# Image attention of a fused embedding kernel: value projections placed among the keys, weights spread a unit earlier, token sums moved to GpSimd

### What does this kernel compute?

```python
s = conv_stride                                   # 4
x = features.reshape(b, c, h, s, w, s)
reduce_feats = x.mean((3, 5)).reshape(b, c, hw).transpose(0, 2, 1)
unf = x.transpose(0, 1, 2, 4, 3, 5).reshape(b, c, hw, n).transpose(0, 2, 3, 1)
q = _ln(reduce_feats, ln_q_w, ln_q_b) @ Wq.T      # layer norm over the channels, then 8 heads of 8
kv = _ln(unf, ln_kv_w, ln_kv_b) @ Wkv.T
k, v = (kv[0], kv[1])
attn = jax.nn.softmax(jnp.einsum('bhpd,bhpnd->bhpn', q * scale, k), axis=-1)
aggre = jnp.einsum('bhpn,bhpnd->bhpd', attn, v)
return reduce_feats + aggre @ proj_w.T + proj_b
```

### Which lines change?

On TensorE the projections of keys 2 and 3 come first in the body, then the output projection, values 0 and 1, the scores, and then values 2 and 3 amid the spreads of the second half. The spreads of the first half (`spread(g, 0, ...)`) move from the start of the next body to the end of the unit's own. The statistics of the next unit change places: the sums of the squares start before the query is centred, the mean goes to `p_w` instead of `p_stat`. ScalarE follows that order, scales the window sums by 1/16 in place (`averaged`), and GpSimd adds the projected output to them (`tokens_made`), which VectorE did in one operation with the scaling (`token_done`). The clamp of the variance becomes a maximum of two tensors, one a broadcast column of zeros (`none`). GpSimd makes `w_lo` before `q_norm`. Lines of the diff without a change around them are left out.

```diff
-             ("center4", 64), ("mask4", 128), ("byte_pos", 1), ("eps", 1), ("tiny", 1),
+             ("center4", 64), ("mask4", 128), ("byte_pos", 1), ("none", 1), ("eps", 1), ("tiny", 1),
...
-        agg = sb("agg", [P, 2, WH])
...
+        agg = sb("agg", [P, 2, WH])
...
-                 "weight_done hi_done parts_done v_ready wide_ready wide_copied wv_done reduced proj_ready out_biased token_done fill_go")
+                 "weight_done hi_done parts_done v_ready wide_ready wide_copied wv_done reduced proj_ready out_biased averaged tokens_made fill_go")
...
-                    def spread(both, smp):
+                    def spread(unit, both, smp):
...
-                        wait(pe, s["wide_copied"], 4 * (g - 1) + 2 * both + smp)
+                        wait(pe, s["wide_copied"], 4 * unit + 2 * both + smp)
...
-                    if prev:
-                        pe.wait_ge(s["parts_done"], g)
-                        spread(0, 0)
+                    if cur:
+                        for p in (2, 3):
+                            pe.wait_ge(s["qk_done"], 4 * g + p - 1)
+                            project(p_kv[p % 2], n.wk, u, p, "k_ready")
...
-                    if cur:
-                        pe.wait_ge(s["qk_done"], 4 * g + 1)
-                        project(p_kv[0], n.wk, u, 2, "k_ready")
-                    if prev:
-                        spread(0, 1)
-                    if cur:
-                        pe.wait_ge(s["qk_done"], 4 * g + 2)
-                        project(p_kv[1], n.wk, u, 3, "k_ready")
...
-                        spread(1, 0)
+                        pe.wait_ge(s["wv_done"], 4 * (g - 1) + 1)
+                        project(p_kv[0], n.wv, uv, 2, "v_ready")
+                        spread(g - 1, 1, 0)
+                    if nxt:
+                        wait(pe, s["scored"], g + 1)
+                        square_sums(0)
+                    if prev:
+                        spread(g - 1, 1, 1)
...
+                    if prev:
+                        pe.wait_ge(s["wv_done"], 4 * (g - 1) + 2)
+                        project(p_kv[1], n.wv, uv, 3, "v_ready")
+                    if nxt:
...
-                        pe.wait_ge(x_in[un], 16 * (i_n + 1))
-                        wait(pe, s["scored"], g + 1)
+                        wait(pe, s["wide_copied"], 4 * g)
+                        wait(pe, s["mean_sq_done"], g + 1)
...
-                                last = mm(p_stat[32 * p:32 * p + 32, :], mean32[:, 32 * par:32 * par + 32], window_order(xs[:, un, chunk(p, par)]),
+                                last = mm(p_w[32 * p:32 * p + 32, 0:CHUNK], mean32[:, 32 * par:32 * par + 32], window_order(xs[:, un, chunk(p, par)]),
...
-                    if prev:
-                        spread(1, 1)
-                        pe.wait_ge(s["wv_done"], 4 * (g - 1) + 1)
-                        project(p_kv[0], n.wv, uv, 2, "v_ready")
-                    if nxt:
-                        pe.wait_ge(s["mean_sq_done"], g + 2)
-                        square_sums(0)
-                    if prev:
-                        pe.wait_ge(s["wv_done"], 4 * (g - 1) + 2)
-                        project(p_kv[1], n.wv, uv, 3, "v_ready")
-                    if nxt:
-                        pe.wait_ge(s["q_normed"], g + 2)
-                        mm(p_q[:, first_cols], n.wq[:, :], q_norm[:, :], start=True, stop=True).then_inc(s["q_ready"], 1)
+                        square_sums(1)
...
-                        square_sums(1)
+                        pe.wait_ge(s["q_normed"], g + 2)
+                        mm(p_q[:, first_cols], n.wq[:, :], q_norm[:, :], start=True, stop=True).then_inc(s["q_ready"], 1)
+                    if cur:
+                        pe.wait_ge(s["parts_done"], g + 1)
+                        if nxt:
+                            pe.wait_ge(s["mean_sq_done"], g + 2)
+                        spread(g, 0, 0)
+                    if nxt:
...
+                    if cur:
+                        spread(g, 0, 1)
...
-                    def widen(both, smp):
+                    def widen(unit, both, smp):
...
-                        act.wait_ge(s["wide_ready"], 4 * (g - 1) + 2 * both + smp + 1)
-                        wait(act, s["reduced"], 4 * (g - 2) + 2 * both + 2)
+                        act.wait_ge(s["wide_ready"], 4 * unit + 2 * both + smp + 1)
+                        wait(act, s["reduced"], 4 * (unit - 1) + 2 * both + 2)
...
-                    if prev:
-                        widen(0, 0)
-                    if out:
-                        act.wait_ge(s["proj_ready"], g - 1)
-                        wait(act, s["token_done"], g - 2)
-                        A(out_b[:, :], p_q[:, second_cols], ACT.Identity, bias=n.pb[:, :]).then_inc(s["out_biased"], 1)
-                    if prev:
-                        widen(0, 1)
...
-                        act.wait_ge(s["cent_ready"], g + 2)
-                        wait(act, s["q_normed"], g + 1)
-                        A(q_cent[:, :], p_q[:, first_cols], ACT.Copy, scale=1.0 / WIN)
-                        A(q_square[:, :], p_q[:, first_cols], ACT.Square, scale=1.0 / WIN).then_inc(s["cent_copied"], 1)
+                    if out:
+                        act.wait_ge(s["proj_ready"], g - 1)
+                        wait(act, s["tokens_made"], g - 2)
+                        A(out_b[:, :], p_q[:, second_cols], ACT.Identity, bias=n.pb[:, :]).then_inc(s["out_biased"], 1)
...
-                        widen(1, 0)
+                        widen(g - 1, 1, 0)
...
-                    if nxt:
-                        act.wait_ge(s["mean_ready"], g + 2)
-                        wait(act, s["var_done"], g + 1)
-                        A(mean_sq[:, :], p_stat[:, :], ACT.Square).then_inc(s["mean_sq_done"], 1)
...
-                        widen(1, 1)
+                        widen(g - 1, 1, 1)
...
-                        act.wait_ge(s["q_var_ready"], g + 2)
-                        A(q_square[:, :], p_q[:, second_cols], ACT.Ln, bias=K("eps")).then_inc(s["q_log_done"], 1)
-                        act.wait_ge(s["q_log_done"], g + 2)
-                        A(q_square[:, :], q_square[:, :], ACT.Exp, scale=-0.5).then_inc(s["q_rstd_done"], 1)
+                        act.wait_ge(s["cent_ready"], g + 2)
+                        wait(act, s["q_normed"], g + 1)
+                        A(q_cent[:, :], p_q[:, first_cols], ACT.Copy, scale=1.0 / WIN)
+                        A(q_square[:, :], p_q[:, first_cols], ACT.Square, scale=1.0 / WIN).then_inc(s["cent_copied"], 1)
+                        A(sums[:, un, :], sums[:, un, :], ACT.Copy, scale=1.0 / WIN).then_inc(s["averaged"], 1)
+                        square(1)
...
-                        square(1)
+                        act.wait_ge(s["mean_ready"], g + 2)
+                        wait(act, s["var_done"], g + 1)
+                        A(mean_sq[:, :], p_w[:, 0:CHUNK], ACT.Square).then_inc(s["mean_sq_done"], 1)
+                        act.wait_ge(s["q_var_ready"], g + 2)
+                        A(q_square[:, :], p_q[:, second_cols], ACT.Ln, bias=K("eps")).then_inc(s["q_log_done"], 1)
+                        act.wait_ge(s["q_log_done"], g + 2)
+                        A(q_square[:, :], q_square[:, :], ACT.Exp, scale=-0.5).then_inc(s["q_rstd_done"], 1)
...
+                    if cur:
+                        widen(g, 0, 0)
+                        widen(g, 0, 1)
+                    if nxt:
...
-                    if out:
-                        dve.wait_ge(s["out_biased"], g - 1)
-                        V.scalar_tensor_tensor(n.tokens[:, 4 * i + u - 2, 0:IMG_T], sums[:, (u + 2) % 4, :], 1.0 / WIN,
-                                               out_b[:, :], ALU.mult, ALU.add).then_inc(s["token_done"], 1)
...
-                        V.tensor_scalar(var[:, :], var[:, :], 0.0, None, ALU.max).then_inc(s["var_clamped"], 1)
+                        V.tensor_tensor(var[:, :], var[:, :], K("none").broadcast_to([P, CHUNK]), ALU.max).then_inc(s["var_clamped"], 1)
...
-                        wait(pool, s["token_done"], g - 2)
+                        wait(pool, s["tokens_made"], g - 2)
...
+                    if out:
+                        pool.wait_ge(s["averaged"], g - 1)
+                        pool.wait_ge(s["out_biased"], g - 1)
+                        G.tensor_tensor(n.tokens[:, 4 * i + u - 2, 0:IMG_T], sums[:, (u + 2) % 4, :], out_b[:, :], ALU.add).then_inc(s["tokens_made"], 1)
...
-                    if nxt:
-                        pool.wait_ge(s["q_rstd_done"], g + 2)
-                        wait(pool, s["q_ready"], g + 1)
-                        G.tensor_tensor(q_norm[:, :], q_cent[:, :], q_square[:, :], ALU.mult).then_inc(s["q_normed"], 1)
...
+                    if nxt:
+                        pool.wait_ge(s["q_rstd_done"], g + 2)
+                        wait(pool, s["q_ready"], g + 1)
```

(7 more changed lines are left out.)

### What does the profiler show before the change?

One profiled execution on the slowest core, in us unless ns is written; L12 is line 12 of the kernel. 1 busy time (PEld: TensorE's weight loads), 2 busy tenths in 40 slices (PEclk: granted clock), 3 DMA queues, 4 the chain that ended last, 5 costly groups with the idle time before them and its releaser, 6 DMA issues. The chain is left out here.

```text
span 2016.9 us, 42253 instructions
## 1 busy us (share of the span) xinstructions
PE 1680.1 (83%) x12394; PEld 1007.3 (50%) x12395; DVE 1493.2 (74%) x4270; ACT 1120.3 (56%) x1836; POOL 1061.1 (53%) x1228
## 2 busy tenths in 40 slices
PE   4888748899899899899578988888872899999997
PEld 2555522222222222222156766666751778888886
DVE  5999937989888998898537777767772556666664
ACT  2888845556556555655366666656651344444443
POOL 0000036656656656655003666656666477777776
PEclk9888879999999999999789999999985999999999
DMA  7555711322222322221200000000001322222221
GB/s 166 133 130 128 216 42 42 126 85 97 111 83 83 125 83 97 111 83 43 42 1 5 30 28 30 27 25 29 28 31 35 65 65 61 67 70 71 68 61 31
DMA packets 117622, 143.92 MB, mean 71 GB/s; under 512 B 16462, under 2 KB 103361, under 8 KB 113296
## 3 DMA queue, kind: packets, MB, share of 16 engines
q1 hardware_dynamic: 101136, 123.34, 21.6%
q0 software_dynamic: 16384, 19.37, 3.0%
HBM read 101.69 MB, written 45.09 MB: 73 GB/s over the span
## 5 line engine op out<-in xcount | busy, mean ns | idle before, releaser
L1784 POOL DMA_INDIRECT out_h<-y,x_rows x320 | 315.0, 984 | 140.7 <-issue 93.3
L1013 POOL TENSOR_TENSOR tree<-xs 128x1024 f32<-128x1024 f32 x64 | 155.4, 2428 | 255.0 <-POOLq L75 252.5
L1729 ACT ACTIVATE act<-p_h 128x512 f32<-128x512 f32 x160 | 95.6, 597 | 249.9 <-PE p_h L1687 249.9
L1529 POOL DMA_INDIRECT pages<-rows,place_i x192 | 194.9, 1015 | 67.6 <-issue 67.3
L1761 DVE SCALAR_TENSOR_TENSOR hid<-p_h,x_rows,act 128x128 f32<-128x128 f32 x640 | 180.2, 344 | 37.2 <-ACT act L1729 31.9
L1711 PE MATMUL p_y<-w,hid_t 128*128 x1280 | 177.0, 279 | 20.8 <-issue 19.4
L741 PE MATMUL p_kv<-xs,wk 64*64 64x512 f32 x1024 | 153.0, 668 | 48.4 <-DVE qk L952 48.3
L937 DVE TENSOR_TENSOR w_wide<-p_kv,w_wide 128x1024 f32<-128x1024 f32 x128 | 155.8, 1221 | 37.5 <-ACT w_wide L866 25.6
L1687 PE MATMUL p_h<-w,xt 128*128 x1280 | 169.9, 274 | 12.5 <-DVE hid L1761 9.4
L952 DVE TENSOR_TENSOR qk<-p_kv,qs 128x1024 f32<-128x1024 f32 x128 | 153.3, 1217 | 34.4 <-PE p_kv L741 34.4
L1711 PEld LDWEIGHTS p_y<-w,hid_t 128*128 128x128 f32 x1280 | 155.5, 190 | 38.9 <-issue 38.6
(11 more groups left out here) (288 smaller groups left out, 4079.7 us busy)
## 6 DMA issues: line engine op xcount, KB each, us to landing
xs<-in_x SPq DMA_DIRECT2D x32, 2048.0 KB, 8.1
pages<-pad SPq DMA_DIRECT2D x16, 1320.0 KB, 9.2
x_rows<-pages SPq DMA_DIRECT2D x160, 132.0 KB
out_h<-y,x_rows POOLq DMA_INDIRECT x320, 2.1
ids<-in_ids SPq DMA_DIRECT2D x16, 256.0 KB, 5.4
pos<-in_pos SPq DMA_DIRECT2D x16, 256.0 KB, 3.4
pages<-rows,place_i POOLq DMA_INDIRECT x192, 2.3
raw<-in_w SPq DMA_DIRECT2D x4, 512.0 KB, 8.3
```

Of the source, the lines that this page charges most:

```text
L1013: G.tensor_tensor(tree1[:, :].rearrange("p (y rowx) -> p y rowx", rowx=128), halves[:, rows, 0, :], halves[:, rows, 1, :], ALU.add).then_i ...
L1529: G.indirect_dma_start(out=n.pages, out_offset=bass.IndirectOffsetOnAxis(ap=place_i[:, (u - 8) % 4, r:r + 1], axis=0), in_=rows[:, (u - 8) ...
L1784: nc.gpsimd.indirect_dma_start(out=out_rows, out_offset=bass.IndirectOffsetOnAxis(ap=rows[:, uo, j, ROW_NO:ROW_NO + 1], axis=0), in_=y[:, ...
```

### What were the times without the change?

| | before |
|---|---|
| time, median of 3 runs | 2019.71 us (2014.19 to 2027.62) |
| profiled execution, its time / its span | 2019.63 us / 2016.9 us |
| busy over the whole span: TensorE, VectorE, ScalarE, GpSimd | 83%, 74%, 56%, 53% |
| stretch 600 to 800 us: TensorE, VectorE, ScalarE, GpSimd busy | 180.55, 179.99, 117.17, 121.45 us |
| one undisturbed unit, distance between its starts on VectorE (603.52 to 624.42 us) | 20.9 us |
| granted TensorE clock in 400 to 600, 600 to 800, 800 to 986 us | 0.94, 0.97, 0.95 |
| ScalarE, mean of one in 400 to 986 us: widening / square of half a unit | 1027 / 1901 ns |
| Exp of the scores / w_hi / square of the mean | 642 / 618 / 598 ns |
| Ln and Exp of the query variance / the two query copies / copy to qs | 492 and 457 / 387 and 381 / 460 ns |

### What did the forecast say?

VectorE was taken to set the pace of 32 image units, with the serial query path limiting the new unit to about 20.0 us; 0.9 to 1.0 us saved over 31 units, 29 us, gave 1991 us, range 1966 to 2016.

### Faster or slower?

The kernel now needs 1.5% less time.

The changed kernel takes 1988.89 us (median of 4 runs, 1987.5 to 1991.01) against 2016.95 us before (4 runs, 2012.66 to 2027.62): a ratio of 0.9854, 95% interval 0.9812 to 0.9896, or 28 us less. The profiled span fell from 2016.9 to 1987.4 us.

The account below looks back on a forecast made before the run.

Parts of the forecast that it names:

- Taking the token off VectorE: Image units: removing the token operation, 0.71 us, from VectorE shortens the distance between starts by about 0.65 us a unit.
- VectorE's sum of work sets the pace: 32 image units: VectorE sets the 21.4 us pace, its starts following one another but for about 1.6 us of waits.
- The clamp as a maximum of two tensors: VectorE in each image unit: max as a two-tensor form takes 0.68 instead of 0.88 us, about 0.15 us gained.
- The serial path: End of maximum's subtraction through ScalarE, GpSimd and TensorE: about 8.8 us on top of 11.1; VectorE waits some 0.7 us.
- The estimate of a unit: Image units: about 20.0 us each, including some 0.7 us of VectorE waiting for queries; 0.9 to 1.0 us saved.
- The waits of VectorE: Image units: 0.85 us wait for widened weights goes; about 0.45 us stays ahead of first values and third key product each.
- Half-clock stretches unchanged: Whole kernel: stretches at the lower granted clock stay as before, so they add no gain or loss.

### Why the number was right and half of its reasons were not

**The main cause.** The kernel is 28 us faster for two reasons of unequal size, both from the new order of the work and neither from the moved work (token, scaling, form of the clamp). The larger one is TensorE's clock. Before, TensorE paused in every unit for about 1.5 us, waiting for VectorE's first product of queries and keys, and behind 14 of these pauses the granted clock fell to 1.2 GHz for a few us, which made that unit 21.5 to 22.5 instead of 20.87 us. Over the 31 distances between units this is 31 x (21.42 - 20.87) = 17 us. The new order has the spread of the weights and a key projection where the pause began and leaves at most 1.1 us; the clock stays at 2.4 GHz (granted 1.00 instead of 0.94 and 0.97). With nothing but that pause filled by repeated matmuls, the old kernel went from 2019.5 to 2001.3 us, 18 us. The smaller one is the unit itself. The 29 inner distances take 20.66 instead of the undisturbed 20.87 us, 6 us in all: VectorE's waits for keys and widened weights shrink from 1.6 to 0.6 us a unit and the token's 0.65 us is gone, but the clamp takes 2.38 instead of 0.90 us, both medians (20.87 - 1.0 - 0.65 + 1.5 = 20.7). The first and the last distance, where the pipeline fills and drains, give another 4 us (38.1 us together, against twice 20.87). The new order without the moved work gives 1975.8 us; the moved work without the new order 2022.3 us against 2020.9, no difference.

**Taking the token off VectorE, counted at 0.65 us a unit: wrong.** It gave nothing. In the new order, with the token put back on VectorE, the kernel took 1987.95 us, not the 2009 us that the count implies; in the old order the whole moved work changed the time by 0.1% (2022.3 against 2020.9 us). The step that failed is that VectorE's sum of work sets the pace. In both orders VectorE's clamp of the variance, ahead of the first product of queries and keys, meets a GpSimd addition of the pixel tree, and it ends a fixed 0.3 us (one tensor) or 0.55 us (two tensors) after that addition. Work removed ahead of it makes the clamp longer by as much: 1.80 us with the token on VectorE, 2.33 us without. The meeting stands in the kernel before as well, where the addition ends at 616.41 and the clamp at 616.69 us:

```profile
615.13 1.28 POOL L1017 TENSOR_TENSOR tree<-tree 128x512 f32<-128x512 f32 x1
...
615.79 0.90 DVE L992 TENSOR_SCALAR score<-score 128x512 f32<-128x512 f32 x1
```

**The clamp as a maximum of two tensors, counted at 0.68 us and 0.15 us of gain: wrong by 1.65 us a unit.** It took 2.33 us. The cause is not the form but the company: the first tree addition (2.36 us, both operands in SBUF) starts about 0.5 us before it. With the one-tensor form put back the clamp still took 2.05 us and the kernel 1982.7 us. With the tree held back until the clamp is done, the same instruction took 0.69 us and the kernel 1954.5 us. The Trainium skill, page "SBUF — State Buffer", section "SBUF: two separate sides", says that VectorE and GpSimd share a pair of ports as an exclusive lock, taken by whichever instruction starts first, if VectorE's has two SBUF inputs or runs in a two-port mode, and that the other "fully blocks". This trace agrees: a clamp of 2.48 us ends 0.56 us after an addition that began before it. The hint stood in the profile of before, where the same clamp on one shape took 426 to 1474 ns, median 899 (durations min/median/max, first and last start):

```profile
L992 DVE TENSOR_SCALAR score<-score x32: 426/899/1474, 295.4 to 957.2; 128x512 f32<-128x512 f32 x32
```

**The serial path: right in kind, wrong in its end.** The forecast had a path from the maximum's subtraction through Exp, widening, query copies, square, w_hi, Ln, Exp and q_norm to the query copy, 8.8 us, and VectorE waiting 0.7 us for the queries. In the changed kernel VectorE hardly ever waits for them (0.2 us in 560 us), because the path leaves at q_norm, the product of the centred query with its scale on GpSimd, for the tree addition behind it, and then the clamp: q_norm starts at 619.94, the addition at 620.62, the clamp ends at 623.53, while the query copy is written by 622.0. With the tree held back, the wait for the queries appears, 0.39 us, and the unit is 19.4 us; the path from the end of the subtraction to the first product of the next unit is then 8.5 us, behind 10.9 us from the unit's own first product, against 8.8 and 11.1 us in the forecast. The estimate of a unit, 20.0 us, was therefore 0.6 us over what the kernel gives without the meeting, and 0.66 us under what the changed kernel took (20.66 us).

**The waits of VectorE: mostly right.** The forecast took away the 0.85 us of waiting for the widened weights and kept 0.45 us ahead of the first values and as much ahead of the third key product. The 0.85 us is gone. Ahead of the first values 0.41 us remain (forecast 0.45); ahead of the third key product 0.17 us (forecast 0.45).

**Half-clock stretches unchanged: wrong by some 16 us in the other direction.** The forecast left the stretches at the lower clock as they were, so the difference between mean and undisturbed distance, some 0.5 us, went into the new unit as well. It went to zero. So 1991 us came out right by luck, as two errors offset each other: the 29 inner distances are 0.66 us longer than forecast, 19 us (the first and the last are 2 us shorter together), and the disturbance, some 16 us, is gone.

### What carries over to other kernels?

An engine's busy time can hold waiting for another engine (the clamp took 2.33 us beside a GpSimd addition, 0.69 us without): compare the duration of an instruction with others of its shape, look at what runs on GpSimd beside it, and see whether its end follows the other's end. Taking work off an engine ahead of such a meeting bought nothing here; moving the meeting did, 34 us with one wait. And a TensorE that idles for 1.5 us a unit can pay for it twice: look at the spread of unit times and the granted clock before adding up a unit, and try to close such pauses, if need be with work that is of no use, which was worth 18 us here.

### What did the runs show of the hardware beyond the forecast?

Both forms of the clamp wait for a GpSimd addition under way: the one-tensor form ends 0.28 us after it and the two-tensor form 0.56 us, so the remainder differs by form and the wait does not. GpSimd pays as well: its next addition (L1014) takes 1.60 us beside a two-tensor clamp, 1.32 us beside a one-tensor clamp, and 1.28 us alone.

TensorE's clock fell to the half level amid steady work, behind pauses as short as 1.1 us. It did so 14 times in 31 distances before, where every unit has a pause of about 1.5 us; 17 times with the moved work alone (pauses of 1.5 to 1.8 us); hardly ever with pauses of 1.1 us (never in the inner units of the changed kernel and of the kernel with the filled pause, twice with the token back on VectorE); and never with 0.8 to 0.9 us (the inner units of the new order alone, and of the changed kernel with the one-tensor clamp). What exactly decides it stays open: pauses of one length were followed by it or not, and the run with the filled pause shortened the pause and raised TensorE's work at once, and these two were not tried apart.
